# Four chained blocks on one core: the third block's weights loaded and folded later in the first stage

## The chip, the core and the metric

The kernel runs on one core of a Trainium2 chip. The metric is the device time of one execution in microseconds, the median of several. TensorE (PE) does the matrix products, VectorE (DVE), ScalarE (ACT) and GpSimd (POOL) work element by element, SyncE (SP) issues transfers. ACT and POOL issue transfers as well. All transfers run on the same 16 DMA engines.

## The reference, cut to what matters

The input `x` has 64 sequences of 32 tokens, 512 wide. Four blocks follow one another, each with a residual sum:

```
x = x + _L0_ffn_ref(_L0_cond_ref(x, ...), ...)    # mix by a gathered 32x32, then a dequantised 512x512
x = x + _L1_ffn_ref(_L1_cond_ref(x, ...), ...)    # paged attention (32 query, 8 key heads), then a routed layer
x = x + _L2_ffn_ref(_L2_cond_ref(x, ...), ...)    # x @ W + (x @ A[i]) @ B[i], then a gated layer
x = x + _L3_ffn_ref(_L3_cond_ref(x, ...), ...)
```

The gated layer of the third block tiles its weight four times, `w = jnp.tile(wq, (1, 4))`, and adds low-rank terms `a1`, `a3`. So the sum of the four column groups of W and of B, and the products W·a and B·a, can stand in place of W and B. The kernel makes these four pieces itself; this is called the fold here.

## The kernel before

The 2048 tokens are 16 groups (`GROUPS`) of 128, numbered from 0. Three stages follow one another: `embed` (first block, and the projection of the first round of attention), `attention` (32 rounds: two halves of the heads by 16 groups) and `tail` (the rest). Within a stage each engine runs its own list of instructions in the order in which it is written, and semaphores tie the lists together. No scheduler moves anything.

In `embed`, PE's list has for each group g: `mix(g + 1)` (the gathered 32x32 blocks), `ffn(g)`, for g from 4 to 9 one of the six pieces `project(t)` of the first round's projection, and `turn(g - 2)` (transposes of the finished group). `mix(g)` needs the input rows of group g, called x(g) here, in one of four buffers `xa`. SP loads them: in turn g it issues the load of x(g + 3) once DVE has finished group g - 1, then one 1024 KB piece of `wqkv` (`WEIGHTS_AT`), the store of the finished group g, and from turn 3 on four 64 KB key pages (`PAGES_AT`). All of these stand in SP's one queue, in that order. POOL's queue carries the gathers of value rows, ACT's queue the stores of the transposed groups.

The fold has four steps:

- ACT issues five loads into the space that the weight `wo` will take later: `w2t` 1024 KB, `b2t` 512 KB, `a13` 256 KB, `w2` 1024 KB and `b2` 512 KB, 3328 KB in all.
- PE computes W·a and B·a in `fold_down`, 24 matrix products (48 passes) into the two PSUM banks that `project` and `turn_q` use as well.
- ACT copies the results out of PSUM (`folded_a` counts the two copies).
- DVE sums the four column groups of `w2` and `b2` (`SUMS_AT`, `folded_v`).

After the last group SP stores the folded pieces to a scratch tensor; the tail stage reads them.

Of the kernel before, what the change touches and what calls it, by code (L numbers as in the profile page):

```python
# [39 lines left out]
NT = (HQH + 2 * HKH) * D // 512  # L40
NQT = HT * D // 512
# [593 lines left out]
def embed(nc, sb, pb, sem, wqkv, wo, dma_wqkv, A, x1_d, x1T_d, tab_d, ident, iota, dma_const, seqf, v_rows, W):  # L635

    fold = inside(wo, FOLD)
    dma_fold, folded_v, turned_down, folded_a = (sem(n) for n in ("a_dma_fold", "a_folded_v", "a_turned_down", "a_folded_a"))
# [51 lines left out]
    dma_q, dma_c, dma_a, dma_t, dma_w4 = sem("a_dma_q"), sem("a_dma_c"), sem("a_dma_a"), sem("a_dma_t"), sem("a_dma_w4")  # L690
# [11 lines left out]
    SPREAD_AT = {1: 1, 5: 2}  # L702
    TABLE_AT = 2

    FOLD_AT = 3
    WEIGHTS_AT = {0: (0,), 1: (1,), 2: (2,), 3: (3,), 4: (4,), 5: (5,)}
    PROJECT_AT = {4: 0, 5: 1, 6: 2, 7: 3, 8: 4, 9: 5}
    PAGES_AT = {3: (0, 0), 4: (0, 1), 5: (0, 2), 6: (0, 3), 7: (1, 0), 8: (1, 1), 9: (1, 2), 10: (1, 3)}
    SUMS_AT = {7: ("w2f", "w2"), 8: ("b2f", "b2")}

    def wait(e, s, n):
        if n > 0:
            e.wait_ge(s, n)

    with nc.Block() as block:  # L715
# [79 lines left out]
        @block.tensor  # L795
        def _(e):
            def mix(g):

                i = g % 2
                for part, (g0, _) in enumerate(MIX_PARTS):  # L800
                    if g == g0:
                        e.wait_ge(bd_ready, GB * (part + 1))
                e.wait_ge(dma_x[g % XB], 16 * (g // XB + 1))
                wait(e, mix_copied, g - 1)
                for c in range(KC):
                    m = e.matmul(ps_y[i][:, c, :], xa[:, g % XB, c * P:(c + 1) * P], bd[:, g, :], start=True, stop=True)
                m.then_inc(mixed, 1)

            def ffn(g):
                i = g % 2  # L810
                e.wait_ge(mix_copied, g + 1)
                wait(e, half_ready, g - 1)
                for c in range(KC):
                    m = e.matmul(ps_f[i][:, :], yT[:, i, c, :], wd[:, c, :], start=c == 0, stop=c == KC - 1)
                m.then_inc(ffn_done, 1)

            def turn(g):
                i = g % 2
                if g == 0:
                    e.wait_ge(dma_const, 32)  # L820
                e.wait_ge(x1_ready, g + 1)
                wait(e, x1T_copied, g - 1)
                for c in range(KC):
                    m = e.transpose(ps_x[i][:, c, :], x1[:, g % 3, c * P:(c + 1) * P], ident[:, :])
                m.then_inc(x1_turned, 1)

            def fold_down():

                e.wait_ge(dma_fold, 16 * 5)
                for k in range(KC):  # L830
                    for c in range(KC):
                        m = e.matmul(ps_wt[:, k, :], fold["w2t"][:, c, k * P:(k + 1) * P], fold["a13"][:, c, :], start=c == 0, stop=c == KC - 1)
                m.then_inc(turned_down, 1)
                for k in range(2):
                    for c in range(KC):
                        m = e.matmul(ps_bt[:, k, :], fold["b2t"][:, c, k * P:(k + 1) * P], fold["a13"][:, c, :], start=c == 0, stop=c == KC - 1)
                m.then_inc(turned_down, 1)

            def project(t):

                if t == 0:
                    e.wait_ge(x1T_copied, 1)
                    e.wait_ge(folded_a, 2)
                e.wait_ge(dma_wqkv[t], 16)
                wait(e, W.summed, t - 1)
                for k in range(KC):
                    m = e.matmul(ps_p[bank_of(t)][:, :], W.xT[:, k, :], wqkv[:, k, 512 * t:512 * t + 512], start=k == 0, stop=k == KC - 1)
                m.then_inc(W.projected, 1)

            def turn_q(t):  # L850
                e.wait_ge(W.rope_step, STEPS1 if t < 3 else STEPS)
                if t == 0:
                    e.wait_ge(W.summed, NQT)
                    e.wait_ge(W.raw_copied, NT)
                wait(e, W.q_copied, t - 1)
                for h in range(4):
                    m = e.transpose(ps_p[t % 2][:, h * P:(h + 1) * P], W.rot[:, 4 * t + h, :], ident[:, :])
                m.then_inc(W.q_turned, 1)

            mix(0)  # L860
            e.wait_ge(deq, 1)
            for g in range(GROUPS):
                if g < GROUPS - 1:
                    mix(g + 1)
                ffn(g)
                if g in PROJECT_AT:
                    project(PROJECT_AT[g])
                if g > 1:
                    turn(g - 2)
                if g == FOLD_AT:  # L870
                    fold_down()
                if g == GROUPS - 1:
                    for t in range(3):
                        turn_q(t)
            turn(GROUPS - 2)
            turn(GROUPS - 1)
            for t in range(3, NQT):
                turn_q(t)

        @block.scalar  # L880
        def _(e):
# [2 lines left out]
            e.dma_start(W.w4[:, :, :], A["rope_w"]).then_inc(dma_w4, 16)  # L884
            for to, of in ((btx, "bt_rows"), (voff[:], "row_off"), (seqi, "seq_all")):
                e.dma_start(to, A[of]).then_inc(dma_t, 16)
            e.wait_ge(dma_q, 16 * 5)
            for name in ("w2t", "b2t", "a13", "w2", "b2"):
                e.dma_start(fold[name], A["c_" + name]).then_inc(dma_fold, 16)
            e.wait_ge(ang_ready, 1)  # L890
            e.activation(sn, ang, ACT.Sin).then_inc(trig, 1)
            e.activation(cs, ang, ACT.Sin, scale=0.5).then_inc(trig, 1)
# [5 lines left out]
            def mix_copy(g):  # L898
                e.wait_ge(mixed, g + 1)
                wait(e, ffn_done, g - 1)  # L900
                e.activation(yT[:, g % 2, :, :], ps_y[g % 2][:, :, :], ACT.Copy).then_inc(mix_copied, 1)

            def turn_copy(g):

                to = W.xT[:, :, :] if g == 0 else x1T[:, g % 2, :, :]
                e.wait_ge(x1_turned, g + 1)
                wait(e, out_xT[g % 2], 16 * (g // 2))
                e.activation(to, ps_x[g % 2][:, :, :], ACT.Copy).then_inc(x1T_copied, 1)
                e.wait_ge(x1T_copied, g + 1)
                e.dma_start(x1T_d[g], to).then_inc(out_xT[g % 2], 16)  # L910

            def raw_copy(t):
                if t == 0:
                    e.wait_ge(rows_made, 3)
                e.wait_ge(W.projected, t + 1)
                if t < NQT:
                    e.activation(W.raw[:, 4 * t:4 * t + 4, :], ps_p[bank_of(t)][:, :].rearrange("p (h d) -> p h d", h=4), ACT.Copy).then_inc(W.raw_copied, 1)
                    e.wait_ge(W.raw_copied, t + 1)
                    e.activation(ps_p[bank_of(t)][:, :], ps_p[bank_of(t)][:, :], ACT.Square).then_inc(W.squared, 1)
                else:  # L920
                    e.activation(W.v_raw[:, :], ps_p[bank_of(t)][:, :], ACT.Copy).then_inc(W.raw_copied, 1)
# [5 lines left out]

            mix_copy(0)
            for g in range(GROUPS):
                if g < GROUPS - 1:  # L930
                    mix_copy(g + 1)
                if g in PROJECT_AT:
                    raw_copy(PROJECT_AT[g])
                if g > 1:
                    turn_copy(g - 2)
                if g == FOLD_AT:
                    e.wait_ge(turned_down, 1)
                    e.activation(fold["w2f"][:, :, P:FOLDED], ps_wt[:, :, :], ACT.Copy, scale=0.5).then_inc(folded_a, 1)
                    e.wait_ge(turned_down, 2)
                    e.activation(fold["b2f"][:, :, P:FOLDED], ps_bt[:, :, :], ACT.Copy, scale=0.5).then_inc(folded_a, 1)  # L940
                if g == GROUPS - 1:
                    for t in range(3):
                        copy_q(t)
# [9 lines left out]
        def _(e):  # L953
# [44 lines left out]
            for g in range(GROUPS):  # L998
# [15 lines left out]
                if g in PROJECT_AT and PROJECT_AT[g] < NQT:  # L1014
                    t = PROJECT_AT[g]
                    e.wait_ge(W.squared, t + 1)
                    e.tensor_reduce(W.ss[:, 4 * t:4 * t + 4], ps_p[bank_of(t)][:, :].rearrange("p (h d) -> p h d", h=4), AX.X, ALU.add).then_inc(W.summed, 1)
                if g in SUMS_AT:
                    to, of = SUMS_AT[g]
                    e.wait_ge(dma_fold, 16 * 5)  # L1020
# [27 lines left out]
def inside(region, names):  # L1048

    flat, views, at = region[:, :, :].rearrange("p k n -> p (k n)"), {}, 0  # L1050
    for name, shape in names:
        n = int(np.prod(shape))
        v = flat[:, at:at + n]
        views[name] = v.rearrange("p (k n) -> p k n", k=shape[0]) if len(shape) == 2 else v
        at += n
    return views
# [750 lines left out]
```

## Time and profile before

| | us |
|---|---|
| median of 3 runs | 2964.76 |
| lowest run | 2962.05 |
| the profiled execution, its own time | 2962.41 |
| its span, first to last instruction | 2960.7 |
| of the span, `embed` to the first score of attention | 106.8 |

A span is taken from the first to the last instruction of the profiled execution; its own time has 1.7 us more around it. "Granted clock" is the share of TensorE's full clock that the throttle gave: 1.00 is 2.4 GHz, 0.50 is 1.2 GHz. The DMA share is the mean busy share of the 16 DMA engines in a stretch, and may read slightly over 1.

### The profile page before, as it was taken

What the parts mean: (1) busy time and instruction counts of PE and PEld (TensorE: products, weight loads), DVE (VectorE), ACT (ScalarE), POOL (GpSimd) and SP (SyncE); (2) the same over time, 40 slices, a digit from 0 to 9 for tenths busy, and PEclk for the clock granted to TensorE, in tenths of its full rate; (3) what the DMA queues carried; (4) which work ended last, traced back from release to release, by engine and by line L of the source; (5) the groups of instructions that cost most, each with busy time, mean ns of one, the idle gap of its engine ahead of it and who ended that gap; (6) DMA issues with size and microseconds to landing.
All of it is one profiled execution on the core that took longest, in us unless ns stands there. A gap on an engine that the chain in (4) does not pass through costs nothing. (4 is left out here: it accounts for less than half of the span.)

```text
span 2960.7 us, 54276 instructions
## 1 busy us (share of the span) xinstructions
PE 2858.5 (97%) x14004; PEld 1865.9 (63%) x14004; DVE 1963.3 (66%) x4655; ACT 1151.9 (39%) x2478; POOL 1524.1 (51%) x1465
## 2 busy tenths in 40 slices
PE   6889999999999999999999999999999998999997
PEld 4566666666666666666666666666666666555554
DVE  5566666666666666666666666666666666676775
ACT  2444444444444444344444444444444443222222
POOL 6566666656666666666666566666666663000000
PEclk9999999999999999999999999999999999999998
DMA  9544444444444444644444444444444445321110
GB/s 326 190 125 122 123 122 122 124 125 125 125 125 125 125 125 125 209 125 152 152 124 124 121 125 122 120 121 121 121 125 124 123 121 186 100 50 52 43 44 15
DMA packets 431855, 368.15 MB, mean 124 GB/s; under 512 B 89318, under 2 KB 369914, under 8 KB 430746
## 3 DMA queue, kind: packets, MB, share of 16 engines
q1 hardware_dynamic: 378650, 188.76, 22.5%
q0 software_dynamic: 49232, 170.08, 17.5%
q10 hardware_dynamic: 3888, 8.24, 0.7%
q8 instruction: 46, 0.75, 0.1%
q14 instruction: 39, 0.32, 0.0%
HBM read 335.66 MB, written 22.81 MB: 121 GB/s over the span
## 5 line engine op out<-in xcount | busy, mean ns | idle before, releaser
L549 DVE CUSTOM_DVE_ANT_0 ps_s<-ps_s,mask 128x544 f32<-128x544 f32 x512 | 373.5, 729 | 558.8 <-PE ps_s L393 468.4
L302 POOL DMA_INDIRECT v_sb<-in_v_rows_w,v_row x504 | 488.9, 970 | 486.9 <-PE ps_oT L421 275.0
L465 ACT ACTIVATE ps_s<-ps_s,nmax 128x544 f32<-128x544 f32 x512 | 352.3, 688 | 937.9 <-DVE nmax L549 813.2
L361 PE MATMUL ps_t<-wqkv,xT 128*128 128x512 f32 x1488 | 700.2, 593 | 0.0
L416 PEld LDWEIGHTS ps_oT<-pT,v_sb 128*128 128x128 f32 x4096 | 528.1, 192 | 186.9 <-issue 178.8
L416 PE MATMUL ps_oT<-pT,v_sb 128*128 128x128 f32 x4096 | 541.9, 275 | 6.6 <-DMA v_sb<-in_v_rows_w,v_row 6.5
L374 PE MATMUL ps_t<-wo,oT 128*128 128x512 f32 x992 | 508.7, 594 | 0.0
L392 PE MATMUL ps_s<-k_sb,qkT 128*128 128x416 f32 x1024 | 445.1, 516 | 10.1 <-PEq L715 4.8
L401 PEld LDWEIGHTS ps_pT<-ident_sb,p_sb 128*128 128x128 f32 x2048 | 252.9, 141 | 291.4 <-issue 222.5
L586 DVE STREAM_TRANSPOSE qkT<-rot 32x640 f32<-32x640 f32 x496 | 414.4, 836 | 14.4
L560 DVE TENSOR_SCALAR p_sb<-ps_s,rinv 128x512 f32<-128x512 f32 x512 | 384.5, 751 | 26.8 <-DVE rinv L557 0.3
L361 PEld LDWEIGHTS ps_t<-wqkv,xT 128*128 128x128 f32 x1488 | 254.0, 191 | 177.8 <-issue 177.8
L472 ACT ACTIVATE pT<-ps_pT 128x512 f32<-128x512 f32 x512 | 302.5, 591 | 69.0 <-PE ps_pT L401 53.3
L401 PE MATMUL ps_pT<-ident_sb,p_sb 128*128 128x128 f32 x2048 | 310.0, 274 | 19.6 <-DVE p_sb L560 16.6
L393 PEld LDWEIGHTS ps_s<-k_sb,qkT 128*128 128x128 f32 x1024 | 195.3, 191 | 163.8 <-issue 163.8
L130 POOL TENSOR_TENSOR tmp<-raw,tab 128x256 f32<-128x256 f32 (+1 forms) x192 | 207.2, 1092 | 3.2
L134 POOL TENSOR_TENSOR rot<-rot,tmp 128x512 f32<-128x512 f32 (+1 forms) x128 | 197.7, 1545 | 10.0
L122 POOL TENSOR_TENSOR rot<-raw,tab 128x512 f32<-128x512 f32 (+1 forms) x96 | 196.4, 2060 | 9.8 <-POOL raw L114 6.8
L393 PE MATMUL ps_s<-k_sb,qkT 128*128 128x128 f32 x1024 | 197.3, 274 | 0.0
L108 POOL TENSOR_SCALAR ss<-ss 128x4 f32<-128x4 f32 (+1 forms) x128 | 25.0, 195 | 318.2 <-DVE ss L527 292.6
L557 DVE RECIPROCAL rinv<-rsum 128x1 f32<-128x1 f32 x512 | 83.8, 164 | 142.3 <-ACT ps_s L465 127.7
L114 POOL TENSOR_TENSOR raw<-raw,rstd 128x512 f32<-128x512 f32 (+1 forms) x128 | 161.7, 1263 | 18.8 <-POOL rstd L110 16.9
(233 smaller groups left out, 3177.3 us busy)
## 6 DMA issues: line engine op xcount, KB each, us to landing
k_sb<-in_kT SPq DMA_DIRECT2D x2048, 64.0 KB
v_sb<-in_v_rows_w,v_row POOLq DMA_INDIRECT x512
wo<-in_wo_w POOLq DMA_DIRECT2D x2, 4096.0 KB, 14.1
v_new<-v_raw SPq DMA_DIRECT2D x512, 16.0 KB, 1.9
xT<-x1T_scratch POOLq DMA_DIRECT2D x31, 256.0 KB, 4.9
y_scratch<-y_sb SPq DMA_DIRECT2D x31, 256.0 KB
wqkv<-in_wqkv_w SPq DMA_DIRECT2D x6, 1024.0 KB, 12.8
wqkv<-in_wqkv_w POOLq DMA_DIRECT2D x6, 1024.0 KB
```

The source lines that it names most:

```text
L302: e.indirect_dma_start(out=v_sb[:, b % 2, c, :], out_offset=None, in_=A["v_rows_w"], in_offset=bass.IndirectOffsetOnAxis(ap=v_row[:, b, c: ...
L361: m = e.matmul(ps_t[bank_of(t)][:, :], xT[:, k, :], wqkv[:, k, 512 * t:512 * t + 512], start=k == 0, stop=k == KC - 1)
L374: m = e.matmul(ps_t[0][:, :], oT[:, i, h, :], wo[:, h, :], start=h == 0, stop=h == HQH - 1)
L392: e.matmul(ps_s[u % 2][:, FROM:512], q, k_sb[:, b % 2, 0:PAGES1, h, :], start=True, stop=True)
L393: e.matmul(ps_s[u % 2][:, 512:FROM + KEYS], q, k_sb[:, b % 2, PAGES1:NPP + 1, h, :], start=True, stop=True).then_inc(scored, 1)
L401: m = e.transpose(ps_pT[:, c * P:(c + 1) * P], p_sb[:, u % 2, c * P:(c + 1) * P], ident[:, :])
L416: m = e.matmul(ps_oT[:, h, :], v_sb[:, b % 2, c, h * D:(h + 1) * D], pT[:, u % 2, c, :], start=h == 0 and c == 0, stop=False)
L465: e.activation(scores(u), scores(u), ACT.Exp, bias=nmax[:, u % 2:u % 2 + 1], scale=-1.0, accum_out=rsum[:, u % 2:u % 2 + 1]).then_inc(expe ...
L472: e.activation(pT[:, u % 2, :, :], ps_pT[:, :].rearrange("p (c n) -> p c n", c=LC), ACT.Copy).then_inc(p_copied_a, 1)
L549: e.tensor_tensor_reduce(out=scores(u), in0=scores(u), in1=mask[:, b % 2, :], scale=-SCALE, scalar=3e38, op0=ALU.add, op1=ALU.min, accum_o ...
L560: e.tensor_scalar(p_sb[:, u % 2, :], scores(u)[:, 0:L], rinv[:, u % 2:u % 2 + 1], None, ALU.mult).then_inc(normed, 1)
L586: e.transpose(qkT[at, b, :, :], rot[rows, :, at]).then_inc(q_turned, 1)
```

## The change

The five loads leave the head of ACT's list, where they stood behind the first loads of the kernel, and stand at the head of ACT's turn 5 (`FOLD_LOAD_AT`). `fold_down` and ACT's two copies move from turn 3 to turn 11 (`FOLD_AT`), DVE's two sums from turns 7 and 8 to turns 11 and 12. As the products now come behind the six projections in the shared PSUM banks, `fold_down` waits until these have been read, and `turn_q` waits for the copies; `project(0)` no longer does.

```diff
-    FOLD_AT = 3
+    FOLD_AT, FOLD_LOAD_AT = 11, 5
...
-    SUMS_AT = {7: ("w2f", "w2"), 8: ("b2f", "b2")}
+    SUMS_AT = {11: ("w2f", "w2"), 12: ("b2f", "b2")}
...
             def fold_down():
 
+
                 e.wait_ge(dma_fold, 16 * 5)
+                e.wait_ge(W.summed, NQT)
+                e.wait_ge(W.raw_copied, NT)
...
                 if t == 0:
                     e.wait_ge(x1T_copied, 1)
-                    e.wait_ge(folded_a, 2)
...
                 if t == 0:
-                    e.wait_ge(W.summed, NQT)
-                    e.wait_ge(W.raw_copied, NT)
+                    e.wait_ge(folded_a, 2)
...
-            e.wait_ge(dma_q, 16 * 5)
-            for name in ("w2t", "b2t", "a13", "w2", "b2"):
-                e.dma_start(fold[name], A["c_" + name]).then_inc(dma_fold, 16)
...
             for g in range(GROUPS):
+                if g == FOLD_LOAD_AT:
+
+                    for name in ("w2t", "b2t", "a13", "w2", "b2"):
+                        e.dma_start(fold[name], A["c_" + name]).then_inc(dma_fold, 16)
                 if g < GROUPS - 1:
                     mix_copy(g + 1)
```

On ACT, from the copy of turn 4's transposed group (`x1T`) to the copies of turn 5. Before (`wo` is the space of the fold, `yT` the result of `mix`, `raw` that of `project`):

```order
L908 ACTIVATE x1T<-ps_x 128x512
L910 DMA x1T_scratch<-x1T 128x512
L901 ACTIVATE yT<-ps_y 128x512
L917 ACTIVATE raw<-ps_p 128x512
L919 ACTIVATE ps_p<-ps_p 128x512
```

The same place of the changed kernel:

```order
L906 ACTIVATE x1T<-ps_x 128x512
L908 DMA x1T_scratch<-x1T 128x512
L931 DMA wo<-in_c_w2t 128x2048
L931 DMA wo<-in_c_b2t 128x1024
L931 DMA wo<-in_c_a 128x512
L931 DMA wo<-in_c_w 128x2048
L931 DMA wo<-in_c_b 128x1024
L899 ACTIVATE yT<-ps_y 128x512
L915 ACTIVATE raw<-ps_p 128x512
L917 ACTIVATE ps_p<-ps_p 128x512
```

The five issues now stand ahead of the copy that `ffn(6)` reads. On PE, turns 11 and 12 before (`mix`, `ffn`, `turn` of each):

```order
L806 MATMUL ps_y<-bd,xa 128x128 x4
L814 MATMUL ps_f<-wd,yT 128x512 x4
L824 MATMUL ps_x<-ident_sb,x 128x128 x4
L806 MATMUL ps_y<-bd,xa 128x128 x4
L814 MATMUL ps_f<-wd,yT 128x512 x4
L824 MATMUL ps_x<-ident_sb,x 128x128 x4
```

The same two turns of the changed kernel:

```order
L806 MATMUL ps_y<-bd,xa 128x128 x4
L814 MATMUL ps_f<-wd,yT 128x512 x4
L824 MATMUL ps_x<-ident_sb,x 128x128 x4
L835 MATMUL ps_p<-wo 128x128 x16
L839 MATMUL ps_p<-wo 128x128 x8
L806 MATMUL ps_y<-bd,xa 128x128 x4
L814 MATMUL ps_f<-wd,yT 128x512 x4
L824 MATMUL ps_x<-ident_sb,x 128x128 x4
```

The 24 products of the fold now stand between `turn(9)` and `mix(13)`.

## Rows read from the trace of the kernel before

**Rows 1.** Busy time by stretch, everything behind the first stage; times in us.

```profile
106.80:2961.00 2854.20, 2787.65 (x13632) 1817.07 (x13632) 1903.01 (x4563) 1116.26 (x2420) 1458.73 (x1405) 0.99 0.39 118
```

**Rows 2.** The same for the first stage: PE, PEld, DVE, ACT, POOL, clock, DMA share, GB/s.

```profile
16.00:26.00 10.00, 7.95 (x31) 6.32 (x32) 6.11 (x9) 4.88 (x7) 8.38 (x9) 1.00 1.01 403
26.00:34.00 8.00, 7.20 (x55) 5.94 (x54) 6.84 (x15) 2.53 (x5) 6.59 (x7) 1.00 0.86 249
34.00:49.80 15.80, 9.51 (x56) 6.41 (x54) 2.58 (x5) 3.26 (x6) 6.58 (x7) 0.99 1.04 396
49.80:57.00 7.20, 7.20 (x24) 4.32 (x25) 2.73 (x7) 0.82 (x2) 0.48 (x2) 0.78 1.07 389
57.00:64.00 7.00, 7.00 (x37) 4.40 (x36) 2.85 (x5) 3.62 (x7) 4.42 (x5) 1.00 1.04 382
64.00:79.50 15.50, 15.50 (x63) 8.69 (x62) 12.31 (x12) 5.49 (x11) 14.07 (x10) 1.00 0.52 162
```

**Rows 3.** PE in order of time, 31 to 59: start, duration, idle time ahead and releaser.

```profile
31.83 3.74 PE L832 MATMUL ps_p<-wo 128*128 128x128 f32 x32
35.40 1.95 PE L836 MATMUL ps_p<-wo 128*128 128x128 f32 x16
39.35 1.16 PE L806 MATMUL ps_y<-bd,xa 128*128 128x128 f32 x8 [2.00 <-issue]
...
41.61 3.67 PE L847 MATMUL ps_p<-wqkv,xT 128*128 128x512 f32 x8 [0.24 <-issue]
...
49.77 2.08 PE L806 MATMUL ps_y<-bd,xa 128*128 128x128 f32 x8 [4.05 <-DMA xa<-in_x_w]
51.64 1.67 PE L814 MATMUL ps_f<-wd,yT 128*128 128x512 f16 x4
...
57.02 1.06 PE L806 MATMUL ps_y<-bd,xa 128*128 128x128 f32 x8
57.91 1.03 PE L814 MATMUL ps_f<-wd,yT 128*128 128x512 f16 x4
```

**Rows 4.** DMA queues from 12 to 26: packets, MB, share; q10 is ACT's queue.

```profile
q10 hardware_dynamic: 713, 3.40, 59.3%
```

**Rows 5.** DMA queues from 36 to 48; q0 is POOL's, q1 SP's.

```profile
q0 software_dynamic: 782, 2.72, 57.6%
q1 hardware_dynamic: 798, 1.54, 34.9%
q10 hardware_dynamic: 273, 0.49, 11.1%
```

**Rows 6.** SP's queue from 49.8 to 57.

```profile
q1 hardware_dynamic: 2080, 2.51, 96.1%
```

**Rows 7.** SP's transfers in order of time, 33 to 47: start and duration of the issue.

```profile
33.30 1.03 SPq L741 DMA_DIRECT2D wqkv<-in_wqkv_w x1
34.37 5.39 SPq L743 DMA_DIRECT2D x_scratch<-x  x1
42.51 4.20 SPq L754 DMA_DIRECT2D k_sb<-in_kT  x4
46.75 0.59 SPq L723 DMA_DIRECT2D xa<-in_x_w  x1
```

**Rows 8.** ACT in order of time: the copy of `mix(6)`.

```profile
51.88 0.60 ACT L901 ACTIVATE yT<-ps_y 128x512 f16<-128x512 f32 x1 [4.79 <-PE ps_y L806]
```

**Rows 9.** PE in order of time, 82 to 92: the waits of `mix(12)`, `mix(13)` and `mix(14)`.

```profile
82.80 1.16 PE L806 MATMUL ps_y<-bd,xa 128*128 128x128 f32 x8 [0.92 <-DMA xa<-in_x_w]
...
87.22 1.16 PE L806 MATMUL ps_y<-bd,xa 128*128 128x128 f32 x8 [1.96 <-DMA xa<-in_x_w]
...
91.97 1.16 PE L806 MATMUL ps_y<-bd,xa 128*128 128x128 f32 x8 [2.29 <-DMA xa<-in_x_w]
```

**Rows 10.** DVE in order of time: the two sums of the fold.

```profile
69.89 3.75 DVE L1021 TENSOR_REDUCE wo<-wo 128x512 f32<-128x2048 f32 x1
...
77.58 1.93 DVE L1021 TENSOR_REDUCE wo<-wo 128x256 f32<-128x1024 f32 x1
```

## The prediction, made before the changed kernel was run

> **What bounds the kernel now.** The first view to read is busy time by stretch. Behind 106.8 us PE is busy 2787.65 of 2854.20 us [rows 1], and the change touches nothing there but one transfer to a scratch tensor that nobody waits for early. So only the first 106.8 us can move, and everything behind them shifts by what they gain or lose.
>
> The stretches of the first stage [rows 2] show what ends last in each. From 16 to 64 us the DMA engines are full (share 1.01 to 1.07), but for 26 to 34, where it is 0.86. From 64 on they have room (0.52), and PE is busy without a gap until 79.5.
>
> PE's own rows in order of time say what the full DMA engines cost. `mix(5)` starts at 39.35 after 2.00 us of idle time that the view can't place. `mix(6)` waits 4.05 us for the load of x(6), until 49.77, and PE comes out of that wait at half its clock: 0.78 is granted in the mean from 49.8 to 57 [rows 2], `mix` takes 2.08 us in place of 1.06, `ffn` 1.67 in place of 1.03 [rows 3]. From `mix(7)` at 57.02 on no wait is left. So the arrival of x(6) sets the pace up to 57, and PE after that.
>
> **The change part by part: what leaves the start.** The five loads are 3328 KB, or 3.41 MB, and ACT's queue moved 3.40 MB in 713 packets between 12 and 26 us [rows 4]: they are over when the wqkv pieces start. The stretch behind them, 26 to 34, has a share of 0.86 [rows 2], so no backlog of theirs is handed on. What can come of the freed time is bounded by that gap: 0.14 x 8 = 1.1 us, if all later transfers move up by it. I take 0, since x(5) and x(6) are issued in this gap or behind it and then stand behind 1024 KB pieces of wqkv in SP's queue.
>
> `fold_down` leaves turn 3: from 31.83 to 37.35 PE is 5.5 us shorter of work [rows 3]. I read the 2.00 us of idle time behind it as the wait for x(5), because `mix(5)` needs nothing else that is late; then PE only waits longer. Should that be wrong and everything up to `turn(2)` moves up, the wait for x(6) at 49.77 takes it all. The gain is 0 both ways. The longer wait (31.83 to 39.35) may cost clock: the shorter one of 4.05 us was followed by half speed for 1.02 us of `mix` and 0.64 of `ffn`, 1.7 us together [rows 3]. The 4.05 us of idle time ahead of `mix(6)` hide that here; without that cover it would be 1.7.
>
> **What the loads meet in turn 5.** ACT reaches them after the copy of turn 4, at about 47 to 49 us, when the DMA engines are full and stay full up to 64 [rows 2]. The issues themselves are hidden: ACT idles 4.79 us ahead of the copy of `mix(6)` [rows 8], and five issues of about half a microsecond fit in there. The bytes are not hidden. In a full stretch the queues take turns by packets, not by bytes: from 36 to 48 POOL's queue passed 782 packets and SP's 798, but 2.72 MB against 1.54 [rows 5]. The fold's packets average 3.40 MB / 713 = 4.8 KB [rows 4], SP's 2.51 MB / 2080 = 1.2 KB [rows 6], so each turn of the fold costs SP's queue four of its own.
>
> Who waits is read from SP's queue [rows 7]. Behind x(6) stand a wqkv piece (1024 KB), a store (256), four key pages (256) and x(7) (256): 1792 KB, or 1.84 MB. From 49.8 to 57 the queue moved 2.51 MB in 7.2 us [rows 6], so x(7) landed at about 49.8 + 1.84 / 2.51 x 7.2 = 55.1. `mix(7)` takes it at 57.02 [rows 3]: 1.9 us of slack. The 1.84 MB are some 1500 packets of SP's, over twice the 713 of the fold, so the whole fold passes before x(7) is through. It needs 59.3% of 14 us = 8.3 us of all engines [rows 4]. The stall at `mix(7)` is then 8.3 - 1.9 = 6.4 us. The bounds are 0 (SP's queue is served first, or the loads come in pieces between its packets without delaying them) and 8.3 (no slack left). I take 6.4, which rows of the same 713 packets give. If ACT is a little late, x(8) takes the place of x(7): it is issued one turn later behind an equal queue. wqkv(2) to wqkv(5) have more slack than x(7), since a turn's `mix` comes ahead of its `project`.
>
> The Trainium skill (DMA: Bandwidth & Descriptors, Specifications) gives about 358 GB/s as what HBM yields to one core; by that 3.41 MB would take an estimated 9.5 us, and the sum would come out 1.2 us higher. Rows 2 show 382 to 403 GB/s in the full stretches, over that figure, so the measured 8.3 stands.
>
> After a stall of 6.4 us, longer than the 4.05 that cost PE its clock, `mix(7)` and `ffn(6)` start at half speed: 1.02 + 0.64 = 1.7 us more [rows 3]. Bounds: 0 (the clock holds) and 3 (`project(2)`, 3.67 us at full speed, begins slow as well). From there PE runs without a gap, so nothing gives this back.
>
> **What comes to turns 11 and 12.** `fold_down` adds 5.5 us to PE between `turn(9)` and `mix(13)`. This is the place where PE waited for x(12), x(13) and x(14): 0.92 + 1.96 + 2.29 = 5.2 us [rows 9]. These loads depend on DVE and on SP's queue and not on PE being early, so I set the 5.5 against the 5.2: 0.3 us. DVE's sums, 3.75 and 1.93 us [rows 10], leave turns 7 and 8, where they held up x1 and so SP's later loads, which makes these earlier. In turn 11 the first runs beside `fold_down`; the second, in turn 12, may push the last groups by part of its 1.93 us. The semaphores that `fold_down` and `turn_q` now wait for are set turns ahead. Bounds: -3 (the earlier loads remove more than the fold adds) and +5.5 (no wait is left for the fold to fill). I take +0.3.
>
> Sum: 0 + 6.4 + 1.7 + 0.3 = 8.4 us. Against the profiled execution, 2962.4, that is 2970.8. That execution lies 2.4 under the median of the three runs shown and 0.4 above the lowest, so its time stands for an ordinary one; I say 2971.
>
> **The rivals.**
>
> *The loads hide.* They slip between SP's packets, or x(7) was earlier than worked out, and no input is late: 0 + 0 + 0.3, 2961 to 2965. For it: the engines have room from 64 us on (0.52), and nobody needs the fold before turn 11. Against it: the equal packet counts of rows 5, where a second queue cut SP's to a third of the bytes. Chance 0.2.
>
> *Faster.* If the start's DMA time is a backlog after all and x(5) and x(6) land up to 8.3 us sooner, PE can use the 5.5 us of the fold that it no longer runs in turn 3. With the stall of turn 6 at most 6.4 - 5.5 = 1 us and the clock kept, and with the loads hidden besides, it comes to 2954 to 2960. It decides whether SP's queue is held up between 26 and 34 by anything of ACT's; the share of 0.86 there speaks against it [rows 2]. Chance 0.1.
>
> *Slower than forecast, at turn 11.* Without DVE's sums in turns 7 and 8, x(12) to x(14) land before PE asks for them. Then the 5.2 us of waits are gone already, the fold's 5.5 stand alone on PE, and the last transposes move by them: 2970.8 + 5.2 = 2976. It decides when x(13) and x(14) are in their buffers by the end of `turn(9)`. For it: PE arrives later there by the stall, while SP's issues are no later than PE. Against it: those loads wait for groups that PE itself makes, so they are late with it. Chance 0.1.
>
> *The change doesn't do what it says*, that is, the fold isn't there by turn 11: some 30 us lie between its loads and its products, against 8.3 of transfer. I give it no share of its own.
>
> **How the numbers follow.** The forecast, a stall of 4 to 8 us in turn 6 or 7 and its clock, has 0.6, and 2967 to 2975. The range of 2961 to 2977 takes in the hidden loads and part of the slower rival; it leaves out the faster one and the rest of the slower. About 2%, or 59 us, is what a measurement of this kernel can tell from no change, and the part of the kernel that moves is 106.8 us long. No case comes near that: within 2% has 0.98, faster and slower 0.01 each.
>
> **What the profile of the changed kernel would show.** Right: `mix(5)` still at about 39 and `mix(6)` at about 50, with no products of the fold before them; then a DMA wait of some 6 us at `mix(7)` (or `mix(8)`), where before there was none, and half clock behind it; ACT's queue moving 3.4 MB between 48 and 62; the six projections ending at about 87 in place of 79; `fold_down` in turn 11 with hardly a wait around it; the first score of attention at about 115 in place of 106.8. Wrong: `mix(6)` clearly before 49 (the start mattered), no wait at `mix(7)` and `mix(8)` (the queues share otherwise than I think), or the end of the stage moved by more than the end of the projections (the fold in turn 11 costs its own time).

## Result and profile after

| | before | after |
|---|---|---|
| time, median of 18 runs each on one chip (us) | 2962.05 | 2969.53 |
| ratio to before | 1 | 1.0026 [1.0019, 1.0034] |
| span of the profiled execution (us) | 2960.7 | 2970.2 |
| first score of attention, profiled execution (us) | 106.85 | 115.85 |

The changed kernel is slower by 0.26% [0.19%, 0.34%], that is by 7.7 us [5.6, 10.1]. The predicted 2971.0 and its range hold, and so does "within 2%". Not all of its terms hold. One of the 18 executions of the kernel before took 10631 us; the ratio leaves it out, and the median is the same without it.

Busy time by stretch of the changed kernel, with the columns of [rows 2]:

```profile
34.00:45.54 11.54, 5.89 (x24) 3.31 (x25) 3.37 (x6) 2.75 (x5) 6.14 (x7) 0.94 1.04 389
45.54:62.85 17.31, 8.82 (x24) 4.87 (x24) 3.42 (x8) 2.28 (x4) 4.53 (x6) 0.70 1.04 412
62.85:73.00 10.15, 10.15 (x36) 6.20 (x37) 2.41 (x4) 2.28 (x4) 0.00 (x0) 0.72 0.99 344
73.00:88.00 15.00, 15.00 (x60) 8.31 (x59) 11.38 (x12) 5.16 (x9) 14.02 (x9) 1.00 0.47 154
115.80:2970.00 2854.20, 2787.93 (x13632) 1819.06 (x13632) 1903.28 (x4563) 1116.42 (x2420) 1458.89 (x1405) 0.99 0.40 118
```

The last row is that of [rows 1], 9 us later and otherwise the same (2787.93 against 2787.65 us of PE). So the whole difference lies ahead of the first score. The second row is where it arises: the DMA engines are full for 17.31 us, and PE works for half of them.

PE in order of time, with the columns of [rows 3]:

```profile
34.50 1.16 PE L806 MATMUL ps_y<-bd,xa 128*128 128x128 f32 x8 [0.67 <-DMA xa<-in_x_w]
36.36 3.60 PE L849 MATMUL ps_p<-wqkv,xT 128*128 128x512 f32 x8
45.54 2.07 PE L806 MATMUL ps_y<-bd,xa 128*128 128x128 f32 x8 [5.15 <-DMA xa<-in_x_w]
49.11 4.81 PE L849 MATMUL ps_p<-wqkv,xT 128*128 128x512 f32 x8
53.76 0.60 PE L824 MATMUL ps_x<-ident_sb,x 128*128 128x128 f32 x4
62.85 2.08 PE L806 MATMUL ps_y<-bd,xa 128*128 128x128 f32 x8 [8.49 <-DMA xa<-in_x_w]
64.73 1.91 PE L814 MATMUL ps_f<-wd,yT 128*128 128x512 f16 x4
66.43 4.69 PE L849 MATMUL ps_p<-wqkv,xT 128*128 128x512 f32 x8
71.39 1.06 PE L806 MATMUL ps_y<-bd,xa 128*128 128x128 f32 x8
...
93.62 3.74 PE L835 MATMUL ps_p<-wo 128*128 128x128 f32 x32
97.19 1.95 PE L839 MATMUL ps_p<-wo 128*128 128x128 f32 x16
98.98 1.06 PE L806 MATMUL ps_y<-bd,xa 128*128 128x128 f32 x8
```

Three things are to be seen beside [rows 3]. `mix(5)` and `mix(6)` come 4.85 and 4.23 us earlier than before (39.35 and 49.77). `mix(7)` comes 5.83 us later (57.02), after a wait of 8.49 us for x(7) where there was none, and `mix`, `ffn` and `project(2)` behind it run at half clock and below full clock. The fold's products in turn 11 have no idle time ahead of them or behind.

The queues while PE waits, from 47 to 61 (packets, MB, share; q10 is ACT's queue, q1 SP's):

```profile
q10 hardware_dynamic: 913, 3.74, 65.0%
q1 hardware_dynamic: 1219, 1.54, 30.0%
```

ACT's queue passes the fold's 3.41 MB (and 0.26 MB of a store of `x1T`): 3.41 / 3.74 x 65.0% x 14 = 8.3 us of all engines, the value of [rows 4]. SP's queue passes more packets, but with 1.54 MB less than half of the bytes, as in [rows 5]. The stretch moves 412 GB/s. That is over the 358 that the prediction quoted from the Trainium skill (DMA: Bandwidth & Descriptors, Specifications). The Trainium skill (Perfetto Trace Analysis, Roofline) says that this is a core's share when its neighbour is busy too, and that one core alone can pull more, up to some 435. The 412 of the second row agrees with that.

What it does to SP, in order of time:

```profile
43.82 0.91 SPq L723 DMA_DIRECT2D xa<-in_x_w  x1
44.77 3.22 SPq L741 DMA_DIRECT2D wqkv<-in_wqkv_w  x1
48.04 7.21 SPq L743 DMA_DIRECT2D x_scratch<-x  x1
55.45 4.64 SPq L754 DMA_DIRECT2D k_sb<-in_kT  x4
```

x(7) is issued at 43.82, earlier than in [rows 7] (46.75), and is used 19.0 us later. The issues behind it take 3.22, 7.21 and 4.64 us, so SP itself stands still while the fold passes. Before, the same three took 0.68, 2.92 and 1.96 us.

ACT in order of time, its issues of the fold and, at turn 11, its two copies:

```profile
42.16 0.46 ACTq L931 DMA_DIRECT2D wo<-in_c_w2t  x1
...
44.22 0.47 ACTq L931 DMA_DIRECT2D wo<-in_c_b  x1
47.65 0.60 ACT L899 ACTIVATE yT<-ps_y 128x512 f16<-128x512 f32 x1 [5.88 <-PE ps_y L806]
...
97.39 0.60 ACT L940 ACTIVATE wo<-ps_p 128x512 f32<-128x512 f32 x1 [2.98 <-PE ps_p L835]
99.18 0.38 ACT L942 ACTIVATE wo<-ps_p 128x256 f32<-128x256 f32 x1 [1.19 <-PE ps_p L839]
```

The five issues end at 44.69, ahead of the copy that then waits for PE until 47.65: they cost ACT nothing. They come some 5 us earlier than the 47 to 49 that the prediction named, since turn 4 was earlier.

### The profile page after: what moved, and what is told of

The parts are those of the page before. It is cut to its first block and busy times, and to the rows that moved or that the text cites. A ratio compares the mean times of both kernels' runs of the same rounds, so it can differ in the third digit from the quotient of the medians.

```text
span 2970.2 us, 54277 instructions
## 1 busy us (share of the span) xinstructions
PE 2863.4 (96%) x14004; PEld 1870.0 (63%) x14004; DVE 1966.3 (66%) x4655; ACT 1152.3 (39%) x2478; POOL 1523.1 (51%) x1465
```

## The experiments

Theory A says that the price is the fold's bytes, which stand ahead of x(7) in a full stretch. Theory B says that the price is the fold's 5.5 us of PE in turn 11. A later question was why the start came earlier, which the prediction had excluded. Ratios are to runs of the kernel before on the same chip. Chips differ (the kernel before took 2960 us on one and 2966 on another), so ratios are compared, not times; of the four rows with six buffers the first three come from one chip and the fourth from another. "First score" is the end of the first stage in the profiled execution; in all kernels but one the rest takes 2850.6 to 2860.3 us from there. That spread is as wide as the change, so a first score counts only together with its ratio.

| kernel | ratio to before | `mix(6)` | `mix(7)` | first score |
|---|---|---|---|---|
| before, three profiles | 1 | 49.77, 51.66, 49.85 | 57.02, 57.28, 55.47 | 106.85, 106.53, 104.62 |
| after, two profiles | 1.0026 [1.0019, 1.0034] | 45.54, 45.90 | 62.85, 62.81 | 115.85, 114.76 |
| loads at the start, products in turn 11 | 0.9996 [0.9987, 1.0006] | 46.68 | 54.25 | 103.53 |
| loads in turn 8 | 1.0022 [1.0012, 1.0031] | 45.93 | 55.30 | 116.20 |
| loads half in turn 5, half in turn 8 | 1.0013 [1.0004, 1.0022] | 45.53 | 58.35 | 111.37 |
| after, idle products in turn 3 | 1.0085 [1.0071, 1.0099] | 49.46 | 63.25 | 115.12 |
| after, six buffers for x | 0.9992 [0.9983, 1.0001] | 37.54 | 43.17 | 102.67 |
| loads at the start, six buffers | 0.9966 [0.9954, 0.9978] | 37.65 | 43.28 | 97.24 |
| before, six buffers | 0.9969 [0.9957, 0.9981] | 46.63 | 52.26 | 97.91 |
| loads in turn 8, six buffers | 0.9992 [0.9983, 1.0001] | 37.37 | 42.99 | 100.88 |
| before, products in turn 2 | 1.0001 [0.9992, 1.0009] | 48.26 | 56.39 | 105.06 |

**The loads back at the start.** The five loads return to the head of ACT's list; products, copies and sums stay in turns 11 and 12.

```diff
+            e.wait_ge(dma_q, 16 * 5)
+            for name in ("w2t", "b2t", "a13", "w2", "b2"):
+                e.dma_start(fold[name], A["c_" + name]).then_inc(dma_fold, 16)
...
-                if g == FOLD_LOAD_AT:
-
-                    for name in ("w2t", "b2t", "a13", "w2", "b2"):
-                        e.dma_start(fold[name], A["c_" + name]).then_inc(dma_fold, 16)
```

> The changed kernel with the five loads back at the head of ACT's list; products, copies and sums stay in turns 11 and 12. Theory A (the loads in turn 5 hold up x(7) in SP's queue, and that alone makes the change slower): no wait at mix(7), the projections end at 79 or earlier, 2958 to 2963 us. Within A, the 4.2 us that mix(6) came sooner in the changed kernel (45.54 in place of 49.77) have two possible sources. A1, the loads had held up SP's queue at the start: they are back, so mix(6) is at about 50 again and the time at 2962. A2, the products of the fold in turn 3 had: they are gone, mix(6) stays at 45 to 46 and the time is 2958. Rival B (the products in turn 11 cost their 5.5 us and the wait at mix(7) is only what is left after the start's gain): about 2967.

PE in order of time in this kernel:

```profile
35.02 1.16 PE L806 MATMUL ps_y<-bd,xa 128*128 128x128 f32 x8 [2.42 <-DMA xa<-in_x_w]
46.68 2.08 PE L806 MATMUL ps_y<-bd,xa 128*128 128x128 f32 x8 [5.77 <-DMA xa<-in_x_w]
54.25 1.16 PE L806 MATMUL ps_y<-bd,xa 128*128 128x128 f32 x8
```

The wait at `mix(7)` is gone, and the ratio of 0.9996 leaves at most 1.8 us of the 7.7. B falls: the products stand in turn 11 here too. `mix(5)` and `mix(6)` come within 1.2 us of the changed kernel (34.50 and 45.54) although the fold's bytes pass at the start, so it isn't the loads that free the start, but what left turn 3: the products, the copies or the wait for them.

The changed kernel shows what the loads left behind at the start, with the columns of [rows 2]:

```profile
16.00:26.00 10.00, 8.18 (x36) 6.51 (x37) 6.08 (x10) 1.79 (x3) 8.16 (x10) 1.00 0.18 63
```

The DMA engines are nearly idle there (0.18 in place of 1.01), and no other transfer uses the room: x(5) and x(6) are issued at 28.10 and 31.19, hardly earlier than before (28.87 and 32.28).

**The loads in turn 8.**

```diff
-    FOLD_AT, FOLD_LOAD_AT = 11, 5
+    FOLD_AT, FOLD_LOAD_AT = 11, 8
```

> The changed kernel with the five loads in turn 8 in place of turn 5, where the DMA engines had a share of about 0.5 or less before. Theory A: mix(6) at 45 to 46 as in the changed kernel, little or no wait at mix(7) and mix(8), the projections end at about 75, 2956 to 2960 us, faster than both kernels. If the loads only move the wait to x(11) or x(12), 2962 to 2966. Rival B: about 2963 to 2967.

PE in order of time in this kernel, `mix(12)`:

```profile
87.68 2.08 PE L806 MATMUL ps_y<-bd,xa 128*128 128x128 f32 x8 [5.64 <-DMA xa<-in_x_w]
```

The wait at `mix(7)` falls to 1.91 us, but the ratio stays at 1.0022: a wait of 5.64 us at `mix(12)`, with the half clock behind it, has taken its place, since x(12) is issued while the fold passes. The share of 0.52 behind 64 us [rows 2] was no room for 3.41 MB in one piece. The expectation of 2956 to 2960 us was wrong. The other case that it named, a wait moved to x(11) or x(12), is what came, at 2967.3 in place of 2962 to 2966. The profiled execution took 2971.7 us, where the median is 2967.3, so its first score of 116.20 is late for this kernel.

**Half in turn 5, half in turn 8.** `w2t`, `b2t` and `a13` (1792 KB) stay in turn 5, `w2` and `b2` (1536 KB) go to turn 8.

```diff
-    FOLD_AT, FOLD_LOAD_AT = 11, 5
+    FOLD_AT, FOLD_LOAD_AT = 11, {5: ("w2t", "b2t", "a13"), 8: ("w2", "b2")}
...
-                if g == FOLD_LOAD_AT:
-
-                    for name in ("w2t", "b2t", "a13", "w2", "b2"):
+                if g in FOLD_LOAD_AT:
+
+                    for name in FOLD_LOAD_AT[g]:
```

> The changed kernel with w2t, b2t and a13 (1792 KB of 3328) in turn 5 and w2 and b2 in turn 8. Theory A with turns by packet (all packets of the fold pass before x(7)): the delay of x(7) falls with the bytes, from 8.3 to about 4.5 us, the wait at mix(7) from 8.5 to about 4.5 us, and the time by some 4 to 5 us to 2964 to 2966. If the wait hung on the number of loads, or on ACT issuing them, or on the first of them alone, it would stay near 8 and the time near 2969. Rival B: no change, 2969.

PE in order of time in this kernel, `mix(7)`:

```profile
58.35 2.08 PE L806 MATMUL ps_y<-bd,xa 128*128 128x128 f32 x8 [5.26 <-DMA xa<-in_x_w]
```

`mix(7)` comes at 58.35 in place of 62.85, and the first score at 111.37 in place of 115.85: 4.5 us less at both places. 1536 KB are 46% of the fold, and 46% of 8.3 us are 3.8. The wait of 5.26 us and the median of 2966.4 are a little over the 4.5 and the 2964 to 2966 expected. The stall goes with the bytes, as A says.

**Idle products in turn 3.** The changed kernel with 24 products of the identity matrix in turn 3, in the form of the fold's; they compute nothing that is used.

```diff
+                if g == 3:
+                    for k in range(KC):
+                        for c in range(KC):
+                            e.matmul(ps_wt[:, k, :], ident[:, :], ident[:, :], start=c == 0, stop=c == KC - 1)
+                    for k in range(2):
+                        for c in range(KC):
+                            e.matmul(ps_bt[:, k, :], ident[:, :], ident[:, :], start=c == 0, stop=c == KC - 1)
```

> The changed kernel with 24 extra products of the identity in PE's turn 3, of the shape and count of the fold's, whose results nobody reads. It tells whether the work in turn 3 held up x(5) and x(6) before. If it did (A2): mix(5) at 38 to 39 and mix(6) at 49 to 50, and the time some 4 us above the changed kernel, 2973. If not (A1): mix(5) at 37.5, when the extra products end, mix(6) at 45 to 46 as in the changed kernel, and the time unchanged at 2969 to 2970.

PE in order of time in this kernel, `mix(5)` to `mix(7)`:

```profile
39.59 1.06 PE L806 MATMUL ps_y<-bd,xa 128*128 128x128 f32 x8
...
49.46 2.08 PE L806 MATMUL ps_y<-bd,xa 128*128 128x128 f32 x8 [4.07 <-DMA xa<-in_x_w]
...
63.25 2.08 PE L806 MATMUL ps_y<-bd,xa 128*128 128x128 f32 x8 [5.20 <-DMA xa<-in_x_w]
```

`mix(5)` falls back to 39.59, so the products alone delay it. `mix(6)` falls back to 49.46, but it waits 4.07 us for x(6), and x(6) by itself moves by 3 us between profiles of one kernel (below); one profile doesn't show that the products delay `mix(6)`. `mix(7)` still comes at 63.25, though x(7) is issued 3 us later than in the changed kernel (46.79), and the first score comes at 115.12: the start's lead has no worth in the changed kernel, because x(7) arrives when it arrives. The time of the whole, 0.85% up, is outside both expectations and doesn't come from there. Between the first score and the end this execution takes 2868.5 us in place of 2854.4, some 0.6 to 2 us in about every second round of attention, though nothing was changed in these rounds. What causes it wasn't found.

**The kernel before, a second and a third time.**

> The kernel before, profiled a second time. If the late x(6) belongs to the order of the kernel, PE again starts mix(6) at 49 to 50.5 after a DMA wait of 3.5 to 4.5 us, and SP's store in turn 3 again takes over 4 us to issue. If it was chance of one execution, mix(6) comes at 45 to 47, as in the kernels without the products in turn 3, and the first score lies at about 103 in place of 106.8.

> The kernel before, profiled a third time. Its first two profiles agree in the first score (106.85 and 106.53) but not in what came last ahead of mix(6): x(6) until 49.77 in one, the copies of the fold ahead of project(0) until 44.74 in the other (mix(6) at 51.66). If both stand behind the products in turn 3, mix(6) again lies at 49 to 52 and the first score at 106 to 108. If x(6)'s last part straggled by chance in the first and PE's half clock was chance in the second, mix(6) can come at 46 to 48, with the first score at 102 to 104.

PE in order of time in the third profile:

```profile
37.31 1.95 PE L836 MATMUL ps_p<-wo 128*128 128x128 f32 x16
39.10 1.06 PE L806 MATMUL ps_y<-bd,xa 128*128 128x128 f32 x8
44.28 5.30 PE L847 MATMUL ps_p<-wqkv,xT 128*128 128x512 f32 x8 [3.26 <-issue]
49.85 1.06 PE L806 MATMUL ps_y<-bd,xa 128*128 128x128 f32 x8
```

ACT in the same profile, its two copies of the fold:

```profile
39.44 0.60 ACT L938 ACTIVATE wo<-ps_p 128x512 f32<-128x512 f32 x1 [5.01 <-PE ps_p L836]
43.79 0.38 ACT L940 ACTIVATE wo<-ps_p 128x256 f32<-128x256 f32 x1 [3.75 <-remote]
```

Here `mix(6)` waits for no load at all. `project(0)` does wait, for 3.26 us, until ACT's second copy of the fold is through (43.79 + 0.38 = 44.17), and then runs at a granted clock of 0.68 (5.30 us in place of 3.67). The second profile reads the same (`project(0)` at 44.74, `mix(6)` at 51.66). In the first, the one that the prediction had, the copy came at 41.13 and `project(0)` at 41.61, and x(6) was the last. So the fold holds the start by a second path, which the wait for x(6) had covered.

**Products in turn 2.** The kernel before, with its fold one turn earlier.

```diff
-    FOLD_AT = 3
+    FOLD_AT = 2
```

> The kernel before with the fold's products and copies in turn 2 in place of turn 3, its loads unchanged; PE then reaches them at about 28.7 and is through with them at about 34.4, where in turn 3 they run to 37.4 to 39.2. In three profiles of the kernel before, ACT's second copy of the fold started 3.7 to 5.0 us behind the end of its products as PE's rows give it, and project(0) behind that copy at 41.6 to 44.7. Theory A (this late copy is what the departure of the fold from the start gives back, and it is late because of the full DMA engines behind 34): the copy follows within 1 us, by about 35.5, project(0) starts by 39 to 40, mix(6) waits for x(6) until 45.5 to 47, the first score is at 102 to 104 and the time 2 to 4 us below that of the kernel before. Rival (the copy is late behind these products wherever they stand): the copy starts at 38 to 40, 3 us earlier than before, and mix(6) is still held by project(0) or x(6) to 47 or later; the time is within 2 us of that of the kernel before.

PE in order of time in this kernel:

```profile
32.39 1.95 PE L836 MATMUL ps_p<-wo 128*128 128x128 f32 x16
...
38.85 3.60 PE L847 MATMUL ps_p<-wqkv,xT 128*128 128x512 f32 x8
...
48.26 2.08 PE L806 MATMUL ps_y<-bd,xa 128*128 128x128 f32 x8 [5.38 <-DMA xa<-in_x_w]
```

ACT in the same kernel:

```profile
34.38 0.38 ACT L940 ACTIVATE wo<-ps_p 128x256 f32<-128x256 f32 x1 [1.19 <-issue]
```

The copy now follows its products at once (34.38, PE's row ends at 34.34), and `project(0)` starts at 38.85 without a wait, as the first theory of this expectation said. But x(6) comes at 48.26, 1.6 to 2.7 us later than in the kernels without early products, and the time is that of before (1.0001), not 2 to 4 us below it. In this profile, then, one path gone doesn't make the start early. Why x(6)'s last part comes at 45.5 to 46.7 in the five profiles without early products at four buffers, and at 46.4 to 49.7 with them, is open.

**The changed kernel a second time.**

> The changed kernel, profiled a second time. If the wait at mix(7) belongs to the place of the loads, it is again 7 to 10 us long and the first score lies at 114.5 to 117. If x(6) at 45.5 belongs to the products having left turn 3, mix(6) starts at 44.5 to 47 again. A wait at mix(7) under 5 us would say that the first profile caught a straggling part of x(7).

`mix(6)` starts at 45.90 and `mix(7)` at 62.81 after a wait of 8.44 us; the first score lies at 114.76. Both signs are there again.

**Six buffers for x**, in the changed kernel, in the kernel with the loads at the start, in the kernel before, and with the loads in turn 8. The edit is the same in all four:

```diff
-XB = 4
+XB = 6
```

> The changed kernel with six buffers for x in place of four, so that each load of x is issued two turns earlier, ahead of the fold's loads up to x(9). Theory A (the price of the change is x(7) behind the fold's bytes in SP's queue): no wait is left at mix(7), the half clock behind it is gone, and the time falls from 2969 by 7 to 12 us, to 2957 to 2962, level with the same edit of the kernel before within 4 us. Rival (the DMA engines are full up to 64 us whatever the order, so a wqkv piece is late where x(7) was): mix(7) does not wait but a projection in turn 6 to 9 waits 5 to 8 us, and the time stays at 2965 to 2970.

> The loads of the fold at the head of ACT's list as before, its products in turn 11, and six buffers for x. In the run with four buffers mix(5) and mix(6) waited 2.42 and 5.77 us for x(5) and x(6), and that kernel took 2959.6. If these waits are the loads' distance in SP's queue, both go; the half megabyte more at the head costs at most 1.4 us (0.52 MB at 382 GB/s). Theory A: 2950 to 2956, first score at 95 to 100. Rival (the bytes bound): the wait moves to project(0) or project(1), whose wqkv pieces then land later, and the time is 2957 to 2961.

> The kernel before with six buffers for x alone, as the base for the other two. Its waits at mix(5) and mix(6) are 2.00 and 4.05 us and the half clock behind them 1.7 us. Theory A: they go, 2953 to 2958, first score at 98 to 102. Rival (bytes bound): 2958 to 2962, with the wait at a projection.

> The changed kernel with six buffers for x and the loads in turn 8. With four buffers and the loads in turn 8 the stall came at mix(12), 5.64 us, because x(12) stood behind the fold in SP's queue. With six, x(12) and x(13) are issued in turns 7 and 8, ahead of the fold or beside its start. Theory A (what counts is whether an input that PE needs within the next 8 us is issued behind the fold): no wait over 1 us is left at mix(11) to mix(13), the wait for wqkv(3) at project(3) stays under 3 us, and the time is 2949 to 2955, like the kernel with six buffers and the loads at the start (2955) or a little better. Rival (the 8 us of bytes are paid wherever they pass before the first score): a wait of 4 to 6 us at mix(13) or mix(14), 2957 to 2962.

PE in order of time in the changed kernel with six buffers:

```profile
56.00 6.67 PE L849 MATMUL ps_p<-wqkv,xT 128*128 128x512 f32 x8 [4.60 <-DMA wqkv<-in_wqkv_w]
...
64.15 1.16 PE L806 MATMUL ps_y<-bd,xa 128*128 128x128 f32 x8 [1.04 <-DMA xa<-in_x_w]
```

The same with the loads at the start:

```profile
53.50 5.19 PE L849 MATMUL ps_p<-wqkv,xT 128*128 128x512 f32 x8 [2.67 <-DMA wqkv<-in_wqkv_w]
```

And with the loads in turn 8:

```profile
54.13 6.32 PE L849 MATMUL ps_p<-wqkv,xT 128*128 128x512 f32 x8 [3.59 <-DMA wqkv<-in_wqkv_w]
...
76.08 1.16 PE L806 MATMUL ps_y<-bd,xa 128*128 128x128 f32 x8 [1.74 <-DMA xa<-in_x_w]
```

And in the kernel before, `project(0)`:

```profile
41.24 5.11 PE L847 MATMUL ps_p<-wqkv,xT 128*128 128x512 f32 x8 [2.97 <-issue]
```

In the changed kernel the wait at `mix(7)` is gone, but `project(3)` waits 4.60 us for its piece of `wqkv` and `mix(9)` 1.04 us for x(9). The rival had 5 to 8 us of such a wait and 2965 to 2970 us, theory A 2957 to 2962; 2963.7 lies between. The kernel is not level with the same edit of before: 0.9992 against 0.9969, some 7 us, where theory A allowed 4. But not all of the 4.60 us is the fold's: with the loads at the start `project(3)` waits 2.67 us as well, and with the loads in turn 8 3.59 us, although the first of these loads is issued only at 62.63.

With the loads at the start the edit gives 0.9966, some 10 us less than before (2955.25 us, inside theory A's 2950 to 2956, where before took 2966.3 on the same chip). The kernel before gains as much by the edit (0.9969), though its `project(0)` still waits 2.97 us for the fold's copy, until 41.24. With the loads in turn 8 the wait at `mix(12)` is 1.74 us in place of 5.64, so the earlier issue of x helps as theory A said, but not to under 1 us; 2955.9 us is between the two expectations, and 0.9992 is not level with the loads at the start, as theory A had it.

All four ratios lie 0.0030 to 0.0034 under those of the same kernels with four buffers. So six buffers help each kernel by some 9 to 10 us, and they don't remove the price of the loads' place: by the ratios, turn 5 costs 0.0030 more than the start with four buffers (1.0026 against 0.9996) and 0.0026 with six (0.9992 against 0.9966). By the first scores the price falls from 11 or 12 us to 5.4 (102.67 against 97.24). The intervals of the ratios don't decide between the two. What is shown is that a late x(7) is not the whole price: with x out of the way other inputs come late.

## Why the prediction was right, and where not

By the prediction's own terms, placed where PE passes:

| | predicted | after | after again |
|---|---|---|---|
| leaving the start, at `mix(6)` | 0 | -4.2 | -3.9 |
| start of `mix(7)` (start and stall together) | +6.4 | +5.8 | +5.8 |
| clock behind it, to the end of `project(5)` | +1.7 | +2.9 | +2.8 |
| from there to the first score | +0.3 | +0.3 | -0.6 |
| sum | +8.4 | +9.0 | +7.9 |

Measured, the first line is contained in the second. The shifts are against the profile on record. `project(5)` ends at 79.25 before, at 88.00 (84.40 + 3.60) and 87.80 after.

**The stall at `mix(7)`: right in mechanism and place.** The turn, the engine, the queue and the 8.3 us of the fold hold, and the runs with half the bytes, with none, and with the loads elsewhere show that the bytes are the cause. With six buffers the same bytes make other inputs late, which the prediction had put aside ("more slack than x(7)"). Its size as a wait was 8.5 in place of 6.4 us, only because PE was there 2.7 us earlier (54.36 in place of 57.02). x(7) was put at 55.1 + 8.3 = 63.4 us and came at 62.8.

**Leaving the start: wrong.** The step that failed is "the wait for x(6) at 49.77 takes it all. The gain is 0 both ways", with its bound of 1.1 us. It took the arrival of x(6) in one execution for a fixed time, and read `mix(5)` as waiting for x(5). Where the products are gone, `mix(5)` waits for x(5) only until 34.5 to 35.0. Three profiles of before show two holds, x(6) in one and the fold's copy ahead of `project(0)` in the others. The change takes the copy away by the wait that it moves from `project(0)` to `turn_q`, an edit that the prediction didn't cost at all. x(6) comes 0.5 to 4 us earlier as well. The term was -4 in place of 0, and `mix(6)` before 49 was one of the prediction's own signs of being wrong. It didn't move the sum, because x(7)'s arrival absorbs it, as the idle products in turn 3 show: a start 4 us later gives the same first score.

**The clock: too small.** The 1.7 us counted `mix` and `ffn`; `project(2)` takes 4.69 in place of 3.60 us as well. The stated bound of 3 was the right value. That the sum came within 1 us of the first score is in part luck: the stall, 0.6 us under its term, and the clock, 1.2 us over it, offset each other.

**Turns 11 and 12: right.** The fold's products take 5.5 us there, and the waits of [rows 9] go: 0.70 us is left at `mix(12)`, none at `mix(13)` and `mix(14)`.

**The rivals.** "The loads hide" and "slower at turn 11" are out by the wait of 8.5 us and by the row above. The 2976 of "slower at turn 11" was miscounted besides: the 5.2 us of waits stand in the time of before, so if they are gone, the fold's 5.5 us come in their place and the sum is again 0.3. "Faster" had its mechanism half: the start does come earlier, but by the products and copies, not by the loads' bytes, and nothing of it outlives `mix(7)`.

## What to carry to other kernels

A transfer that nobody needs soon still costs, if a queue behind it carries something that is needed soon: where the DMA engines are full, ask which input is issued while it passes and when PE uses that. Here half the bytes made about half the stall, and a place three turns later only moved it; back at the start, where nothing else used the DMA engines, the loads cost nothing that was measured. Issuing the needed inputs further ahead helped the kernel before as much as the others, so it is worth doing by itself; that it lowers the price of the loads' place is not settled. A wait read from one execution may be covering another of nearly the same length; a second profile of the kernel before is the cheapest way to see that. And a wait that an edit moves to another instruction is a part of the change, to be costed as one.

## What the runs showed that was not expected

- PE's completions can reach ACT late. In the three profiles of before and the one with six buffers, ACT's second copy starts 3.8, 4.9, 4.5 and 4.3 us behind the end that PE's row gives for its product (41.13 against 37.35 in the first); one turn earlier and in turn 11 it is 0.04 us. It isn't this copy alone. In the first profile ACT's copy of `mix(5)`, the second row here, starts 3.5 us behind the end that PE's row gives (40.51), and in the kernel with idle products, which has no copy there, 2.8 us behind (43.45 against 40.65). The Trainium skill (Perfetto Trace Analysis, Summary: the profiler window per engine type) says that the profile's ends for TensorE are estimates. That fits rows that can be off, but not why they are off here. The cause is open, and with it whether PE or its signal is late.

```profile
41.13 0.38 ACT L940 ACTIVATE wo<-ps_p 128x256 f32<-128x256 f32 x1 [4.39 <-remote]
44.01 0.60 ACT L901 ACTIVATE yT<-ps_y 128x512 f16<-128x512 f32 x1 [2.50 <-remote]
```

- A transfer's issue isn't always half a microsecond: SP's took 7.21 us while the fold passed in the other queue, and 5.39 us in [rows 7] without it. That delays all that SP does next.
- 24 idle products in the first stage made attention 14 us longer, behind a first score at the same place. No run here shows why.
